# A four-layer kernel rebuilt: attention scores, softmax inverse, residual sums and waits in another form, and no dummy products

## What was changed

- **No dummy product.** Both tables of `BUSY` are empty. `pe_busy` is still called and issues nothing.
- **l0.** Keys first, now spread even and odd (`eo`), queries plain. Masks are put into the banks ahead, by lane; the score tile is 32 x 64 with 256 moving columns, and the four row groups alternate (j inside m). Values come behind the scores.
- **Softmax inverse at the heads.** Probabilities are transposed unnormalised. VectorE takes sums, one reciprocal for all (`v_inverse`), spreads it to 256 columns in `xn`; TensorE transposes that, ScalarE copies it (`inv_T`), and VectorE multiplies the heads by it on their way out of PSUM (`v_heads`), in two halves. Value biases go through the output weights instead (`bv` products).
- **Residuals as products.** `x` is brought into the PSUM tile of the rows by a product with the identity, opened ahead of the heads; the statistics read PSUM directly, while ScalarE copies the rows to `x` (`s_rows`). Biases come as one-row products, for layer 2 as broadcast rows made once by TensorE (`pe_bias_rows`, lane 0). The DMA of the bias rows fills one partition instead of 128.
- **Masks of layer 2.** GpSimd adds the scaled mask to both halves.
- **rwkv.** The first mix is folded into two weights (`maa_w1_own` on `xa`, `maa_w1` on the shifted `xa`), made once on GpSimd; decay likewise. The spreads go in pairs of row groups. The multiplied values go to SBUF and one scan covers 512 columns; the fourth part is copied by ScalarE and multiplied by GpSimd. Sum and centring are one set of products (`sums_less_mean`, made once on GpSimd), accumulated as each part is ready. The inverse root takes one Newton step and one of higher order. The bias of the group norm goes through `wo` ahead (`bt`). Cross keys and values are computed in this layer, l3's values beside self attention, its keys behind it.
- **Feed-forwards** in four pieces instead of two halves.
- **Counts for drains.** Instead of a `drain` a step raises an own semaphore and the next waits for its count.
- **Table loads by hand order.** Small activations (`warm`) stand ahead of gelu and exp stages.
- **Order** strings, weight groups and the order of the loads are new.

```diff
 BUSY = (
     {
-        "l0 q": 10, "l0 probsT 1": 1, "l0 hidden": 1, "ln1 normT": 2, "lora": 1, "var_y": 1, "rstd_rows": 9, "wo": 2,
-        "fk": 9, "self normT": 1, "self rows": 1, "cross scores": 6, "l3 q": 4, "l3 scores": 2, "proj maa_g": 3,
     },
     {
-        "l0 hidden": 1, "spread": 1, "var_y": 1, "rstd_rows": 5, "wo": 3, "self probsT 0": 6, "self rows": 1,
-        "cross scores": 2, "cross rows": 6, "l3 rows": 1,
     },
 )
...
+                    if tag == "self":
+                        pe_taken(pe, L, tag, "k", m)
+                    pe_taken(pe, L, tag, "q", m)
+                    for j in range(PT_):
+                        q, t = slice(32 * j, 32 * j + 32), L.bk.tile((tag, "scores", j))
+                        for b in range(G):
+                            ins = pe.matmul(t[b * S:(b + 1) * S, m * 2 * S:(m + 1) * 2 * S], L.q[q, m, b * S:(b + 1) * S],
+                                            L.eo[tag][q, m, b, :, :].rearrange("p r t -> p (r t)"), start=tag != "l3", stop=tag != "l3" or m == CT - 1)
+                        if m == CT - 1:
+                            ins.then_inc(L.bk.full_sem((tag, "scores", j)), 1)
+                yield
+            else:
+                pe_taken(pe, L, tag, "k", 0)
+                pe_taken(pe, L, tag, "k", 1)
+                pe_taken(pe, L, tag, "q")
+                for m in range(CT):
+                    for j in units:
+                        q, t = slice(32 * j, 32 * j + 32), L.bk.tile((tag, "scores", j))
+                        for b in range(G):
+                            ins = pe.matmul(t[b * S:(b + 1) * S, m * 2 * KX:(m + 1) * 2 * KX], L.q[q, m, b * S:(b + 1) * S],
+                                            L.eo[tag][q, m, b, :, :].rearrange("p r t -> p (r t)"), start=False, stop=m == CT - 1)
+                        if m == CT - 1:
+                            ins.then_inc(L.bk.full_sem((tag, "scores", j)), 1)
+                    yield
+
+            if first:
...
+            takers = 2 if tag != "l3" else 1
+            t = pe_open(pe, L, tag, "rows", takers=takers, bank=2 if first else 1)
+            if first:
+                pe.matmul(t[:, C:C + 1], ones_f[0:1, :], eps[0:1, :], start=True, stop=True)
+                pe.wait_ge(sig["x_loaded"].sem, sig["x_loaded"].at())
+            elif tag != "l3":
+                pe.wait_ge(sig["bias"].sem, sig["bias"].at(BIAS[tag]))
+            if tag != "l3":
+                pe.matmul(t[:, 0:C], ident[:, :], L.x[:, :], start=True, stop=False)
+            if first:
+                pe.wait_ge(load["rows"].sem, load["rows"].at())
+                pe.wait_ge(load["o0"].sem, load["o0"].at())
+                pe.matmul(t[:, 0:C], ones_f[0:1, :], bias_rows[0:1, 0:C], start=False, stop=False)
+                for k in range(CT):
+                    pe.matmul(t[:, 0:C], vec("bv0", k).to_broadcast([P, P]), w_o[:, k, :], start=False, stop=False)
+            yield
+            pe_busy(pe, L, tag + " inv", bank=3 if first else 0)
+            pe.wait_ge(sig["inv"].sem, sig["inv"].at(ATT[tag] + 1))
+            t = pe_open(pe, L, tag, "inv", bank=3 if first else 0)
+            for c in range(2):
+                ins = pe.transpose(t[:, c * T:(c + 1) * T], L.xn[:, c * P:(c + 1) * P], ident[:, :])
+            ins.then_inc(L.bk.full_sem((tag, "inv")), 1)
+            yield
+            heads_half(1).then_inc(L.bk.full_sem((tag, "heads")), 1)
+            yield
+            pe.wait_ge(sig["scaled"].sem, sig["scaled"].at(ATT[tag] + 1))
+            t = L.bk.tile((tag, "rows"))
+            pe.matmul(t[:, 0:C], L.headsT[:, 0, :], w_o[:, 0, :], start=tag == "l3", stop=False)
+            pe_taken(pe, L, tag, "heads")
+            pe.matmul(t[:, 0:C], L.headsT[:, 1, :], w_o[:, 1, :], start=False, stop=True).then_inc(L.bk.full_sem((tag, "rows")), 1)
+            yield
+
+        def pe_mlp(pe, L, tag, w1, w2):
...
+            if tag == "m":
+                pe.wait_ge(L.sig["bias"].sem, L.sig["bias"].at(BIAS["m"]))
+            pe.matmul(t[:, 0:C], ident[:, :], L.x[:, :], start=True, stop=False)
+            if tag == "l0":
+                pe.matmul(t[:, 0:C], ones_f[0:1, :], bias_rows[0:1, C:2 * C], start=False, stop=False)
...
+                    pe.matmul(batches(t[0:n, 0:T]), W["maa_w1_own"][:, ct, at:at + n], L.xaS[:, ct, :, 1:S + 1], start=(ct == 0), stop=False)
                 for ct in range(CT):
+                    ins = pe.matmul(batches(t[0:n, 0:T]), W["maa_w1"][:, ct, at:at + n], L.xaS[:, ct, :, 0:S], start=False, stop=(ct == CT - 1))
+                ins.then_inc(L.bk.full_sem(key), 1)
...
+            def spread_values(*which):
+
+                for i in which:
+                    pe_open(pe, L, "spread", i)
...
+                    for i in which:
+                        q, t = slice(32 * i, 32 * i + 32), L.bk.tile(("spread", i))
+                        pe.matmul(batches(t[:, e * MB * S:(e + 1) * MB * S])[:, :, 1:S], spread[q, e, :],
+                                  batches(flat(L.bv)[q, :])[:, :, 0:S - 1], start=True, stop=True)
+                for i in which:
+                    key, qs = ("spread", i), slice(32 * i, 32 * i + 2 * MB)
+                    pe.transpose(batches(L.bk.tile(key))[:, :, 0], L.s0T[qs, :], ident[qs, 32 * i:32 * i + 2 * MB]).then_inc(L.bk.full_sem(key), 1)
...
-        def p_normal(p, L, tag, u):
-            q = L.probs[u].rearrange("p (n k) -> p n k", n=n)
-            p.tensor_tensor(q, q, L.den[:, u, 0:n].unsqueeze(2).to_broadcast([P, n, BANK // n]), ALU.mult).then_inc(L.sig["normal"].sem, 1)
...
+            t = pe_open(pe, L, "yc", takers=2)
+            pe_taken(pe, L, "bonus")
+            pe.matmul(t[:, 0:CT * T], centre, flat(L.bonus), start=True, stop=False)
+            yield
+            pe.wait_ge(sums_ready.sem, sums_ready.at())
+            for i in range(4):
+                pe_busy(pe, L, f"y {i}", bank=(L.bk.turn + 1) % 4)
+                pe.wait_ge(sig["read"].sem, sig["read"].at(i + 1))
+                for e in range(2):
+                    ins = pe.matmul(t[:, 0:CT * T], sums_less_mean[:, 2 * i + e, :], L.state[:, i, e * MB * S:(e + 1) * MB * S],
+                                    start=False, stop=(i, e) == (3, 1))
+                if i == 3:
+                    ins.then_inc(L.bk.full_sem(("yc",)), 1)
...
+            t = pe_open(pe, L, "wo", "rows", takers=2)
+            pe_taken(pe, L, "l0m", "rows")
+            pe.matmul(t[:, 0:C], ident[:, :], L.x[:, :], start=True, stop=False)
+            pe.wait_ge(sig["bt"].sem, sig["bt"].at())
+            for k in range(CT):
+                pe.matmul(t[:, 0:C], L.bt[:, k, :], W["wo"][:, k, :], start=False, stop=False)
+            yield
+            pe.wait_ge(load["kv"].sem, load["kv"].at())
+            pe.wait_ge(sig["ctxT_loaded"].sem, sig["ctxT_loaded"].at())
+            ctxT = lambda ct: L.ctxT[:, ct, :]
+            pe_cols(pe, L, ("cross", "k"), W["l2_k2"], ctxT)
...
+        def v_rows(v, L, key):
+
+            v.wait_ge(L.bk.full_sem(key), L.bk.full_at(key))
+            v.bn_stats(L.stats, L.bk.tile(key)[:, 0:C]).then_inc(L.bk.taken_sem(key), 1)
+            v.wait_ge(L.bk.taken_sem(key), L.bk.taken_at(key, 1))
+            v_moments(v, L, L.stats, L.mv)
...
-            p, den = L.probs[u].rearrange("p (n k) -> p n k", n=n), L.den[:, u, 0:n]
-            v.tensor_reduce(den, p, AX_X, ALU.add)
-            v.drain()
-            ins = v.reciprocal(den, den)
-            if u < UNITS[tag] - 1:
-                ins.then_inc(L.sig["den"].sem, 1)
-            else:
-                v.drain()
-                v.tensor_tensor(p, p, den.unsqueeze(2).to_broadcast([P, n, BANK // n]), ALU.mult).then_inc(L.sig["normal_v"].sem, 1)
+            v.tensor_reduce(L.den[:, n * u:n * u + n], L.probs[u].rearrange("p (n k) -> p n k", n=n), AX_X, ALU.add).then_inc(L.own_v.sem, L.own_v.up())
+
+        def v_inverse(v, L, tag):
+
+            v.wait_ge(L.own_v.sem, L.own_v.n)
+            v.reciprocal(L.den, L.den).then_inc(L.own_v.sem, L.own_v.up())
+            v.wait_ge(L.own_v.sem, L.own_v.n)
+            v.tensor_copy(L.xn.rearrange("p (n d) -> p n d", d=D), L.den.unsqueeze(2).to_broadcast([P, NH, D])).then_inc(L.sig["inv"].sem, 1)
+
+        def v_heads(v, L, tag):
+
+            v.wait_ge(L.bk.taken_sem((tag, "inv")), L.bk.taken_at((tag, "inv")))
+            v.wait_ge(L.bk.full_sem((tag, "heads")), L.bk.full_at((tag, "heads")))
+            h = L.bk.tile((tag, "heads"))
+            v.tensor_tensor(L.headsT[:, 0, :], h[:, 0:T], L.inv_T[:, 0, :], ALU.mult).then_inc(L.sig["scaled"].sem, 1)
+            v.tensor_tensor(L.headsT[:, 1, :], h[:, T:2 * T], L.inv_T[:, 1, :], ALU.mult).then_inc(L.bk.taken_sem((tag, "heads")), 1)
...
+            def scan(i):
+                v.tensor_tensor_scan(L.state[:, i], flat(L.wS), L.state[:, i], 0.0, ALU.mult, ALU.add).then_inc(sig["scanned"].sem, 1)
...
+            for u in range(2):
```

(11 more changed lines are left out.)

1485 lines of the change are left out of this document (799 added, 686 removed), and 3 rows, old and new, of the table WEIGHTS.

## What the kernel has to compute

```python
x = L0(ctx, x, mask)   # perceiver attention: x asks, keys and values from [ctx; x] (128 keys), 16 heads of 16;
                       # out = rmsnorm(attn @ out_w + out_b + x); gelu(out @ w1 + b1) @ w2 + b2 + x
x = L1(x, ctx)         # rwkv: layernorm, token shift, five lora mixes, decay, a scan over 64 positions with an
                       # 8x8 state per head (32 heads), group norm per head, gate, Wo; then relu^2 channel mix
x = L2(x, ctx, masks)  # layernorm, self attention (causal-like mask), cross attention, gelu mlp, each + residual
x = L3(x, ctx, mask)   # attention on layernorm(ctx); x + tanh(gate) * out
```

## The kernel as it stood

| | us |
|---|---|
| median of 3 timed runs | 227.25 |
| lowest and highest of them | 223.59, 227.68 |
| span of the profiled execution, slowest core (core 0) | 225.2 |
| spans of the eight cores | 211.6 to 225.2 |
| busy on core 0: TensorE, VectorE, ScalarE, GpSimd | 194.2, 122.4, 90.7, 57.5 |

### Profiler output for the unedited kernel

How to read it: one execution, slowest core, us unless ns; L and a number is a source line. 1 busy time by engine, 2 the same in 40 slices (tenths; PEclk the granted TensorE clock), 3 DMA queues, 4 the chain that set the end, 5 groups by cost and what they waited for, 6 DMA issues and landing times.

```text
span 225.2 us, 4180 instructions; the slowest of 8 cores (211.6 to 225.2 us)
## 1 busy us (share of the span) xinstructions
PE 194.2 (86%) x1556; PEld 145.9 (65%) x1556; DVE 122.4 (54%) x293; ACT 90.7 (40%) x262; POOL 57.5 (26%) x86
## 2 busy tenths in 40 slices
PE   6599999779997999995878799669758689999993
PEld 2587778569884878873337397536545459986662
DVE  0257582531355117799767656996487763007460
...
DMA packets 5059, 14.46 MB, mean 64 GB/s; under 512 B 1744, under 2 KB 3504, under 8 KB 4400
## 3 DMA queue, kind: packets, MB, share of 16 engines
...
HBM read 13.95 MB, written 0.26 MB: 63 GB/s over the span
## 4 chain that ended last, share of the span: by engine, by line
PE 58%; DVE 18%; ACT 9%; DVEq 5%; issue 4%; DMA 3%; POOL 1%; ACTq 0%
PE l_banks L497 7%; PE l_banks L384 7%; PE l_banks L506 6%; PE l_banks L428 6%; PE l_banks L352 6%; PE l_banks L364 6%; PE l_banks L377 4%; DMA w_a<-in_w_a 3%; DVE l_work L845 3%; PE l_banks L441 3%; ACT l_work L1118 2%; PE l_banks L345 2%; ACT l_work L1209 2%; PE l_banks L477 2%; ACT l_work L1145 2%
## 5 line engine op out<-in xcount | busy, mean ns | idle before, releaser
L1327 POOL TENSOR_TENSOR l_work<-l_work,l_small 128x512 f32<-128x512 f32 x12 | 12.5, 1042 | 55.2 <-DVE l_small L791 55.2
L345 PE MATMUL l_banks<-ones_bf 128*128 128x512 bf16 x80 | 24.8, 428 | 1.3 <-POOLq L1424 1.2
L1118 ACT COPY l_work<-l_banks 128x512 f32<-128x512 f32 x20 | 11.7, 609 | 21.9 <-PE l_banks L352 21.8
L352 PE MATMUL l_banks<-ident,l_work 128*128 128x128 f32 x80 | 16.0, 360 | 2.9 <-POOL l_work L1327 2.7
L1315 POOL TENSOR_TENSOR l_small<-l_small,scalars 128x1 f32<-128x1 f32 x10 | 5.5, 552 | 47.2 <-DVE l_small L748 47.2
L789 DVE TENSOR_REDUCE l_small<-l_work 128x8 f32<-128x512 f32 (+1 forms) x20 | 13.5, 676 | 6.5 <-ACT l_work L1209 4.0
L352 PEld LDWEIGHTS l_banks<-ident,l_work 128*128 128x128 f32 x80 | 12.7, 187 | 6.4 <-POOL l_work L1327 4.3
L345 PEld LDWEIGHTS l_banks<-ones_bf 128*128 128x128 bf16 x80 | 8.0, 107 | 10.2 <-issue 4.3
L428 PE MATMUL l_banks<-l_first,l_eo_l 32*128 32x128 f32 x64 | 13.8, 378 | 0.0
L1185 ACT ACTIVATE l_work<-l_banks,vecs 128x128 f32<-128x128 f32 x32 | 9.1, 368 | 11.4 <-PE l_banks L497 11.4
L428 PEld LDWEIGHTS l_banks<-l_first,l_eo_l 32*128 32x128 f32 x64 | 11.8, 271 | 2.9 <-issue 2.9
...
## 6 DMA issues: line engine op xcount, KB each, us to landing
...
```

The costliest lines, as they stand in the source:

```text
L345: pe.matmul(L.bk.all[:, i * BANK:(i + 1) * BANK].rearrange("p (n k) -> p n k", k=P), ones_bf[:, :], ones_bf[:, :].unsqueeze(1).to_broadcas ...
L352: ins = pe.transpose(t[:, i * P:(i + 1) * P], src, ident[:, :])
L1118: s.copy(out, src).then_inc(L.bk.free_sem(key), 1)
L1327: p.tensor_tensor(q, q, L.den[:, u, 0:n].unsqueeze(2).to_broadcast([P, n, BANK // n]), ALU.mult).then_inc(L.sig["normal"].sem, 1)
```

## On the chip

New time over old: 0.874, so faster.

The change makes the kernel faster: 195.53 us (median of 4 runs, 195.02 to 197.17) beside 225.43 for the old kernel on the same chip, a ratio of 0.874 with a 95% interval of 0.866 to 0.881. In most runs of the old kernel the cores of one die are held back beside those of the other, or the whole run is; every ratio with an interval in this document leaves such runs out, so it is not the quotient of the two medians (0.867 here). The forecast was 204, the range 190 to 220. The profiled execution has a span of 193.8 us on its slowest core.

What follows compares the result with a forecast made beforehand. TensorE was taken to bound feed-forwards and projections, chains through VectorE, ScalarE and GpSimd the rest. Stages gave 200.3 us; -2 for dummies, +4 for clock, +2 for timed over profiled made 204, range 190 to 220.

Steps and rivals of the forecast that it cites:

- the sum at unchanged clock: Whole kernel: the gains and losses of all stages add up to -24.9 us, so 200.3 us.
- the dummies' own term: Removing the 80 dummy products, 4.5 us of core 0's chain but partly waited anyway, saves 2 us.
- I take 0.82 for core 0's 0.85, +4: Slowest core: without dummies TensorE's mean granted clock falls to 0.82, costing 4 us.
- l0 -8: Stage l0: the first feed-forward starts 5 to 12 us earlier than at 49.8 us; 8 us taken.
- Scan stage and attentions together -14.5: Scan and normalisation stage -3.5 us, self and cross attention of layer 2 -11 us, by shorter chains.
- My stages let about 5 of the 22.9 us added through: Whole kernel: of 22.9 us of added TensorE products, only about 5 us reach the path.
- The second rival: TensorE becomes the bound, half of its added work comes through, +6.5 us: 210 to 211; chance 0.22 together with GpSimd delaying VectorE.
- Counts for drains at 0: VectorE's small steps: waiting on its own count instead of draining changes -1.4 to +2 us; 0 taken.
- signs of being wrong: Slowest core's clock under 0.75; scan stage as long with TensorE full; plain VectorE operations over 1.2 us beside GpSimd.
- The first: Whole kernel: chains pay in full and the clock holds at 0.85 or better, 191 to 195 us; chance 0.19.
- The third: Clock falls in gaps of scan stage and attentions where dummies stood; 220 us at a mean of 0.70; chance 0.12.
- The fourth: GpSimd's mask additions and spread product delay VectorE, +8 us at most, 212; chance 0.22 together with TensorE becoming the bound.

Runs made afterwards that it cites:

- E8: The new kernel with the scaled mask added to half 0 on VectorE again, half 1 on GpSimd, in both attentions of layer 2: 196.8 us.

## Afterwards

### Why the prediction came out as it did

The direction and the range held; the likeliest value was 8.5 us too high. That it was not further off is in part luck, as errors of opposite sign met: the sum at unchanged clock was 5.4 us too good and the dummies' own term 2, while the clock was 14 us too bad; another 1.8 us is the old kernel's median, 225.43 with a fourth run instead of 227.25.

**The step that failed is the clock: "I take 0.82 for core 0's 0.85, +4".** It rose, and gave some 10 us. I had two rules of thumb in front of me, that gaps without dummies let the clock fall and that fillers and shorter chains put real work there, and weighed them without a count. The first is true and was priced too low (the old kernel without dummies has 0.803 and 237 us, 0.10 of clock and not 0.03). What outweighed it is for the most part neither: it is the l0 scores, which I had priced for their length only. The masks ahead of them bring the old kernel to 0.952 with its waits as they were. The trace of before had it: 14.5 us at 0.53 on its best core, with TensorE busy in all of them, in the very products that the change rebuilds.

**The dummies' own -2** should have been 0: at equal clock the old kernel is the same with and without them (230.6 and 230.4). A chain's share of a line is not what its removal brings when the line fills a wait.

**The sum at unchanged clock, -24.9,** was too good by about 5; the runs show -19.5.

- l0 -8: measured -8.5, first hidden products at 40.8 us. But the -8 was for an unchanged clock, and about half of the -8.5 is clock by the estimate above; and the reason given, the alternating row groups, explains only a part: in the old kernel moving the masks ahead is enough for the stage, in the new one the order no longer matters.
- Scores 1.5 us a lane: measured 1.12.
- First feed-forward, lora and projections +0.7: measured +0.3.
- Scan stage and attentions together -14.5: measured -7.3 on core 3, and -10.0 with the attentions at full clock. This is where the sum was too optimistic. "My stages let about 5 of the 22.9 us added through" was the weak term: of identity products added to the new kernel six to eight tenths come through. The second rival named the mechanism; it did not decide the time, because of the clock.
- Each attention of layer 2 in 24 us or less: 44.2 us for both, 22 each. Of what the attentions gained, only the move of the mask was undone (E8, some 2.6 us); the softmax inverse at the heads and the residual as a product were not tried apart.
- Counts for drains at 0: about 0.055 us a step, within the bounds given.
- Second feed-forward and l3 -3.1: measured -2.4, at a clock of 0.94 after 1.00.
- TensorE's real work at full clock of 152 us: by the same reckoning 167.2 less 0.063 of 193.8, 155.
- Of the signs of being wrong, a mean clock under 0.75 did not come, but two others did: the scan stage is as long as before with TensorE busy for 40.6 of 44.5 us, and a VectorE operation of the plain size takes 1.55 us beside GpSimd on core 3 (L1134 at 88.83 us; 0.69 at 96.06).

**The rivals.** The first (chains pay in full, the clock holds, 191 to 195) is nearest in time, but by another way: the chains paid less than the forecast and the clock gave the rest. The third (the clock falls) is real as a mechanism and did not come: dummies, masks between scores and half of the waits went together. The fourth (GpSimd holds VectorE up, +8) did not decide: undoing the move of the mask costs time. The contention is there in both directions, though. GpSimd's product by sx on core 3, first beside a VectorE product that reads PSUM, then beside the scan of 73.3 to 74.9 us:

```profile
70.89 0.73 POOL L1614 TENSOR_TENSOR l_work<-l_work,l_inT 128x256 f32<-128x256 f32 x1
...
73.78 1.64 POOL L1614 TENSOR_TENSOR l_work<-l_work,l_inT 128x256 f32<-128x256 f32 x1
```

The Trainium skill ("SBUF — State Buffer", section "Who interferes with whom") says that a VectorE instruction with two SBUF inputs contends with a GpSimd instruction that reads SBUF, and that the later one waits. The trace agrees in the single pairs, 1.41 for 0.68 us and 1.64 for 0.73. That this would put 8 us on the sum does not hold here.
